# Other orders of column sums, set-asides and gathers, and the first sample's second product in f16, in a two-layer graph kernel

## The chip, the cores and the metric

The kernel runs on all 8 cores of one Trainium2 chip. Each core gets 4 of the 32 samples and works alone; nothing is exchanged between cores. The metric is the device time of the slowest core in microseconds. A core has five engines with queues of their own: PE (TensorE, matrix products into PSUM), DVE (VectorE), ACT (ScalarE), POOL (GpSimd) and SP (here only the queue that issues loads and stores). Each queue runs its instructions in the order in which the program lists them, and waits on semaphores that other queues raise. So an instruction that waits holds back all that is written behind it on its engine.

## The reference, cut to what matters

Per sample, x is a 256 x 1024 matrix (features by nodes).

```python
h = jnp.maximum(_layernorm(x, axis=-1), 0.0)
# _L0_gnn_ref(h, W1 = adj, b1, W2 = adj, b2):
fv = h.mean(axis=1)                      # one value per node
sim = nf[:, :, None] * nf[:, None, :]    # nf = fv / ||fv||: an outer product
_, idx = jax.lax.top_k(sim, 9);  idx = idx[..., 1:]
# A[i, idx[i]] = 1, made symmetric, diagonal 1; rows divided by their sums
g   = relu(A_norm @ (h.T @ W1.T + b1))
out = x + (A_norm @ (g @ W2.T + b2)).T
```

Since `sim` is an outer product, every node has the same neighbours: the 8 "hubs", which are the nodes ranked 2nd to 9th by column sum. For an ordinary node a row of A_norm is its own column and the 8 hub columns, each over 9; for a hub it is the mean over all nodes. So each layer is one 256 x 256 by 256 x 1024 product per sample, plus a vector per sample that comes from the hub columns, and 8 hub columns that are written separately.

## The kernel before

A core holds its 4 samples (n = 0 to 3) in SBUF, each as 2 tiles (k or m = 0, 1) of 128 partitions x 1024 columns. `TILES` lists the 8 tiles as (n, k).

**Normalisation.** For each tile DVE takes `bn_part` twice (statistics of 512 columns) and `bn_end`, ACT takes a square root (`std_dev`), DVE runs `inverse_std`, `newton_a`, `newton_b`, `newton_c`, `shift` on one value per partition, and ACT writes h (`h_tile`). The DVE steps of one tile are laced with the statistics of the next in the loop over `zip(TILES[2:], TILES[3:])`. Into this loop three small steps are laced that carry a bound on the size of layer 1: `bound_largest`, `bound_power`, `bound_inverse`, then PE's `bound_all` (a 128 x 2 product that spreads it over the partitions), then DVE's `bound_copy`, which waits for `bound_all` and releases `scales` on POOL.

**Column sums and ranking.** `colsum(n)` on PE adds the columns of h into PSUM, one row per sample. When all four are done DVE runs `rank` (the 8 hubs of all four samples at once), while ACT copies the sums (`colsum_back`). `doubts` on DVE checks for ties and empty sums; its flags are read by PE's `flag`, late in the program.

**First product.** `gemm1_k0` and `gemm1_k1` are its halves over k. Samples 0 and 1 are taken in f32 from h, samples 2 and 3 in f16 with three terms: h is split into a high and a low half (`h_high`, `h_low`, on POOL and ACT), and high x high, low x high and high x low are added. A product fills one of three PSUM buffers (the last number of a step in `PE_ORDER`); it has to be copied out (`set_aside`, by ACT or DVE) before the buffer is filled again.

**Between the products**, per sample: the 8 hub columns are collected (`gather`, on ACT for sample 0 and on POOL for 1 to 3), DVE forms the bias that they give (`bias1`), ACT applies scale, bias and relu (`g_tile`), ACT or POOL or DVE form the sum over hubs (`excess`, `hub_excess_of_mean`) and the value for hub columns (`hub_value` on DVE for samples 0 and 1, `hub_values` on POOL for 2 and 3). g is split into f16 halves (`g_high`, `g_low`), and the 8 hub columns are then overwritten (`set_hubs`). For sample 0 the kernel before does not split: DVE adds a vector to g in f32 (`add_q`), and `set_hubs_f32` writes 4 columns on ACT and 4 on POOL.

**Second product and output.** `gemm2(n, m)` waits for the hub columns of its sample. Sample 0 is taken in f32 (`PRODUCT2_F32`), the others in f16 with three terms. DVE scales each 512-column piece and adds x (`output`), and SP stores it.

The orders are written by hand: `PE_ORDER` for PE, and at the end of each engine's block the list of its steps.

## Time and profile before

| | |
|---|---|
| median of 3 runs | 73.85 us (73.67 to 74.06) |
| the profiled execution: its time | 73.3 us |
| its span, first to last instruction, slowest core (core 5) | 71.5 us |
| spans of the 8 cores | 70.8 to 71.5 us |
| mean granted TensorE clock of the cores | 0.986 to 1.000 |
| busy in the span: PE, DVE, ACT, POOL | 62.1, 54.6, 47.0, 32.6 us |

All times below are of core 5 and in microseconds from the start of its span. The span is 1.8 us shorter than the execution's time; what lies around it doesn't belong to any instruction. A busy engine is not necessarily the one that sets the end: what counts in each stretch is which wait ends last.

### The profile page before, as it was taken

Reading aid. Unit: us, or ns where it says so; the run is one execution under the profiler, and the core shown is the slowest. Engines: PE = TensorE matmul, PEld = TensorE weight load, DVE = VectorE, ACT = ScalarE, POOL = GpSimd, SP = SyncE. Lnnn points to the kernel's source line nnn. Section 1 sums busy time; section 2 is a strip of 40 time slices with the busy share of each in tenths; the row PEclk is TensorE's granted clock in tenths of the full one; section 3 lists DMA queues with packets and bytes.
Section 4 is the critical chain, followed back from the end, with each engine's and each line's share of the span. In section 5 each row is a group of like instructions: output and inputs, shape, how many; then the busy total and the mean of one; then the engine's idle time right before and its main releaser. Section 6 shows DMA issues by size and latency. Waiting matters only on the chain.

```text
span 71.5 us, 1200 instructions; the slowest of 8 cores (70.8 to 71.5 us)
## 1 busy us (share of the span) xinstructions
PE 62.1 (87%) x306; PEld 32.0 (45%) x306; DVE 54.6 (76%) x164; ACT 47.0 (66%) x91; POOL 32.6 (46%) x98
## 2 busy tenths in 40 slices
PE   1999999869599999999999984999999999999300
PEld 1899874334154333463444422444344444446100
DVE  4785199989999988589084997999999999746600
ACT  1702502868597869899879899999999998000000
POOL 5000000879007999999990044789809631000000
PEclk9999999999999999999999999999999999999995
DMA  0899999995000000000000000000614903977550
GB/s 1 290 132 246 284 339 314 330 300 241 23 0 9 0 0 0 0 0 0 5 5 0 0 0 0 9 0 0 247 46 165 394 32 137 401 305 257 212 167 10
DMA packets 3169, 8.76 MB, mean 123 GB/s; under 512 B 340, under 2 KB 856, under 8 KB 3160
## 3 DMA queue, kind: packets, MB, share of 16 engines
q1 hardware_dynamic: 3008, 8.52, 35.7%
q10 hardware_dynamic: 152, 0.13, 0.6%
q8 instruction: 4, 0.07, 0.4%
q14 instruction: 5, 0.04, 0.2%
HBM read 4.46 MB, written 4.19 MB: 121 GB/s over the span
## 4 chain that ended last, share of the span: by engine, by line
PE 57%; DVE 19%; ACT 9%; issue 5%; POOL 2%; POOLq 0%; DVEq 0%; ACTq 0%
PE ps_ring L1200 32%; PE ps_ring L1173 12%; PE ps_ring L1244 6%; PE ps_cs L1138 6%; DVE stats L772 5%; ACT fv L531 2%; ACT h_f L543 2%; ACT g_f L576 2%; DVE g_f L866 2%; ACT g_f L561 1%; ACT h_split L549 1%; DVE ramp L705 1%; POOL hub_p L326 1%; DVE ident L710 1%; DVE w_raw L728 1%
## 5 line engine op out<-in xcount | busy, mean ns | idle before, releaser
L1200 PE MATMUL ps_ring<-g_split,w_t 128*128 128x512 f16 (+1 forms) x78 | 15.9, 363 | 0.0
L931 DVE SCALAR_TENSOR_TENSOR h_f<-ps_ring,sc,x_sb 128x512 f32<-128x512 f32 (+1 forms) x17 | 11.6, 713 | 2.0 <-PE ps_ring L1200 2.0
L1200 PEld LDWEIGHTS ps_ring<-g_split,w_t 128*128 128x128 f16 x78 | 7.5, 98 | 8.3 <-issue 0.6
L543 ACT ACTIVATE h_f<-x_sb,nmr,rstd 128x1024 f32<-128x1024 f32 x8 | 9.9, 1239 | 1.8 <-DVE nmr L805 1.5
L772 DVE BATCH_NORM_STATS2 stats<-x_sb 128x6 f32<-128x512 f32 x16 | 10.8, 680 | 0.0
L1173 PE MATMUL ps_ring<-h_split,w_t 128*128 128x512 f16 x48 | 10.7, 379 | 0.1
L435 POOL TENSOR_TENSOR h_split<-h_f,h_split 128x1024 f16<-128x1024 f32 x4 | 8.4, 2134 | 0.2
L1200 PE MATMUL ps_ring<-g_f,w_t 128*128 128x512 f32 x16 | 7.1, 597 | 1.3 <-POOL g_f L457 1.3
L920 DVE SCALAR_TENSOR_TENSOR g_split<-g_f,q,g_split 128x1024 f16<-128x1024 f32 x6 | 7.6, 1281 | 0.5 <-ACT g_split L602 0.2
L1173 PE MATMUL ps_ring<-h_f,w_raw 128*128 128x512 f32 x16 | 7.3, 597 | 0.9 <-ACT h_f L543 0.9
L326 POOL COPY hub_p<-g_f 128x2 f32 x24 | 4.9, 258 | 6.2 <-DVE g_f L866 4.8
L537 ACT ACTIVATE std<-meanvar,eps_t 128x1 f32<-128x1 f32 x8 | 2.3, 291 | 8.1 <-DVE meanvar L777 8.1
L1173 PE MATMUL ps_ring<-h_f,w_t 128*128 128x512 f32 x16 | 7.7, 612 | 0.0
L576 ACT ACTIVATE g_f<-g_f,bq,sc 128x1024 f32<-128x1024 f32 x6 | 7.4, 1232 | 0.2 <-DVE bq L857 0.2
L1173 PEld LDWEIGHTS ps_ring<-h_split,w_t 128*128 128x128 f16 x48 | 4.6, 99 | 5.9 <-ACT g_f L561 0.6
L1244 PE MATMUL ps_ring<-ident 128*128 128x128 f32 x30 | 6.0, 380 | 0.1
L1244 PEld LDWEIGHTS ps_ring<-ident 128*128 128x128 f32 x30 | 5.5, 284 | 0.3 <-DVE rows_used L713 0.3
L602 ACT ACTIVATE g_split<-g_f,q 128x1024 f16<-128x1024 f32 x5 | 5.5, 1141 | 0.1
L561 ACT ACTIVATE g_f<-ps_ring 128x1024 f32<-128x1024 f32 x5 | 5.0, 1014 | 0.7 <-PE ps_ring L1173 0.7
L408 POOL TENSOR_SCALAR setup<-setup 128x1 f32<-128x1 f32 x2 | 0.5, 265 | 10.8 <-DVE setup L750 10.8
L1200 PEld LDWEIGHTS ps_ring<-g_f,w_t 128*128 128x128 f32 x16 | 3.0, 190 | 5.1 <-issue 5.1
L468 POOL COPY g_split<-u_split 128x4 f16 x24 | 3.1, 200 | 3.7 <-DVE g_split L920 3.4
(116 smaller groups left out, 89.2 us busy)
## 6 DMA issues: line engine op xcount, KB each, us to landing
...
bias_rows<-b ACTq DMA_DIRECT2D x2, 1.0 KB
```

The costliest lines, as they stand in the source:

```text
L326: ins = copy(hub_p[:, n, :, t:t + 1], g_f32[:, n, :, bass.ds(v, 1)])
L435: pool.tensor_tensor(h_split[:, n, 1, k], h_f32[:, n, k], h_split[:, n, 0, k], ALU.subtract).then_inc(s_hlo[n][k], 1)
L543: nc.scalar.activation(h_f32[:, n, k], x_sb[:, n, k], ACT.Relu, bias=nmr[:, n, k:k + 1], scale=rstd[:, n, k:k + 1], accum_out=h_sum[:, k, ...
L561: nc.scalar.activation(g_f32[:, n, m], unit("gemm1", n, m)[:, :, :].rearrange("p a n -> p (a n)"), ACT.Copy).then_inc(s_aside[n][m], 1)
L576: nc.scalar.activation(g_f32[:, n, m], g_f32[:, n, m], ACT.Relu, bias=bq[:, n, m:m + 1], scale=product1_scale(n, m), accum_out=g_sum[:, n, ...
L602: nc.scalar.activation(g_split[:, n, 0, m], g_f32[:, n, m], ACT.Identity, bias=q8[:, n, m:m + 1]).then_inc(s_ghi[n][m], 1)
L772: c.mark(V.bn_stats(stats[:, n, k, hf], x_sb[:, n, k, hf * HALF:(hf + 1) * HALF]))
L920: V.scalar_tensor_tensor(g_split[:, n, 1, m], g_f32[:, n, m], q8[:, n, m:m + 1], g_split[:, n, 0, m], ALU.add, ALU.subtract).then_inc(s_gl ...
L931: V.scalar_tensor_tensor(result[:, n, m, cols], place(n, m, cols), sc2[:, m:m + 1], x_sb[:, n, m, cols], ALU.mult, ALU.add).then_inc(s_o[n ...
L1173: ins = MM(unit("gemm1", n, m)[:, hf], w[:, m * P:(m + 1) * P], src[:, hf * HALF:(hf + 1) * HALF], start=k == 0 and z == 0, stop=k == KT - ...
L1200: ins = MM(place(n, m, cols), w[:, m * P:(m + 1) * P], src[:, cols], start=z == 0, stop=z == len(terms) - 1)
L1244: MM(ps_ring[2][:, 0, 0:P], ident[:, :], ident[:, :], start=True, stop=True)
```

## The change

Three things change.

PE's order: the column sums of sample 0 are cut into two halves, around `gemm1_k1` of sample 0; `bound_all` stands behind `gemm1_k0(1, 0)` and no longer ahead of all column sums; both halves of the product (1, 1) stand ahead of the column sums of samples 2 and 3; and the products of (2, 0) and (2, 1) follow each other instead of alternating.

The second product of sample 0 is taken in f16 with three terms, like the others. `add_q` and both `set_hubs_f32` go; `g_high(0, 0)`, `g_low(0, 0)` and `g_low(0, 1)` come to DVE, `g_high(0, 1)` comes to ACT, and the hub value of sample 0 is split into f16 halves too (`hub_value_split`, before a part of `hub_value`). Its hub columns are written by ACT (4) and POOL (4).

The other engines' orders: on DVE the small steps of the bound sit inside the laced loop, `row_scale` and `norm(0, 1)` come ahead of `bn_part(1, 0, 0)`, `set_aside(1, 1)` comes to DVE from ACT, `set_aside(2, 1)` stands earlier, and `doubts` stands after the hub value of sample 1. On POOL `add_bias2(1, 0)` comes ahead of `scales`, and the hub columns of sample 0 are written ahead of the gather of sample 2.

```diff
         PE_ORDER = (("warm_early", 8), ("warm", 10), ("weights_raw",), ("bias",), ("warm", 5),
-                    ("gemm1_k0", 0, 0, 0), ("gemm1_k0", 0, 1, 1), ("weights",), ("bound_row",),
-                    ("gemm1_k1", 0, 0, 0), ("gemm1_k1", 0, 1, 1), ("bound_all",), ("colsum", 0),
-                    ("gemm1_k0", 1, 0, 2), ("gemm1_k1", 1, 0, 2), ("colsum", 1),
-                    ("gemm1_k0", 1, 1, 0), ("colsum", 2), ("colsum", 3), ("gemm1_k1", 1, 1, 0), ("sums",),
+                    ("gemm1_k0", 0, 0, 0), ("gemm1_k0", 0, 1, 1), ("weights",), ("bound_row",), ("colsum", 0, 0, 1),
+                    ("gemm1_k1", 0, 0, 0), ("gemm1_k1", 0, 1, 1), ("colsum", 0, 1, KT),
+                    ("gemm1_k0", 1, 0, 2), ("bound_all",), ("gemm1_k1", 1, 0, 2), ("colsum", 1),
+                    ("gemm1_k0", 1, 1, 0), ("gemm1_k1", 1, 1, 0), ("colsum", 2), ("colsum", 3), ("sums",),
...
-        PRODUCT2_F32 = (0,)
+        HUBS_ON_TWO = (0,)
...
-            for k in range(KT):
-                add_bias2(1, k)
+            add_bias2(1, 1)
...
-            hubs += [hub_registers(pool, n) for n in (2, 3)]
+            hubs += [hub_registers(pool, 2)]
+            set_hubs(0, hubs[0])
             gather(pool, pool.tensor_copy, hubs[2], 2)
-            set_hubs_f32(0, hubs[0])
+            hubs += [hub_registers(pool, 3)]
...
-            def set_hubs_f32(n, columns):
+            def set_hubs(n, columns):
...
                 act.wait_ge(s_u[n], 1)
                 for m in range(KT):
-                    act.wait_ge(s_gq[m], 1)
+                    act.wait_ge(s_ghi[n][m], 1)
+                    act.wait_ge(s_glo[n][m], 1)
                 for v in columns[:HUBS_OF_ACT]:
-                    ins = nc.scalar.activation(g_f32[:, n, :, bass.ds(v, 1)],
-                                               u2[:, n].rearrange("p (m o) -> p m o", o=1), ACT.Copy)
+                    ins = nc.scalar.activation(g_split[:, n, :, :, bass.ds(v, 1)], u_split[:, n], ACT.Copy)
...
             set_aside(1, 0)
-            set_aside(1, 1)
             q_values()
...
             g_tile(0, 1)
+            g_high(0, 1)
             g_tile(1, 0)
-            set_hubs_f32(0, hubs0)
+            set_hubs(0, hubs0)
             g_tile(1, 1)
...
-            bn_part(1, 0, 0)
             row_scale()
             norm(0, 1)
+            bn_part(1, 0, 0)
             bn_part(1, 0, 1)
...
                 inverse_std(*tile)
+                if tile == TILES[3]:
+                    bound_power()
                 newton_a(*tile)
+                if tile == TILES[4]:
+                    bound_copy()
                 bn_part(*then, 1)
                 newton_b(*tile)
+                if tile == TILES[3]:
+                    bound_inverse()
...
             rank()
-            doubts()
+            set_aside(1, 1)
             bias1(0)
             excess(0)
             hub_excess_of_mean(0)
-            add_q(0, 0)
+            set_aside(2, 1)
             bias1(1)
-            add_q(0, 1)
+            g_high(0, 0)
+            g_low(0, 0)
             hub_value(0)
-            set_aside(2, 1)
+            g_low(0, 1)
+            hub_value_split(0)
             set_aside(3, 0)
...
             hub_value(1)
+            hub_value_split(1)
+            doubts()
             output(0, 0, (0,))
...
-                if n in PRODUCT2_F32:
-                    terms = [(w_t32[:, k], g_f32[:, n, k]) for k in range(KT)]
-                else:
-                    pe.wait_ge(w_ready, 1 + KT)
-                    terms = [(w_t[:, w, k], g_split[:, n, l, k]) for k in range(KT) for w, l in TERMS]
+                pe.wait_ge(w_ready, 1 + KT)
+                terms = [(w_t[:, w, k], g_split[:, n, l, k]) for k in range(KT) for w, l in TERMS]
```

On PE, from the weights to the last column sum, before (the `ps_cs` rows are column sums, the 128x2 row into `ps_mv` is `bound_all`, the `h_f` rows into `ps_ring` are halves of the first product):

```order
L1128 MATMUL ps_ring<-ident,w_scaled 128x128 x4
L1207 MATMUL ps_mv<-ident,setup 1x128
L1173 MATMUL ps_ring<-h_f,w_raw 128x512 x4
L1212 MATMUL ps_mv<-bound_row,ones 128x2
L1138 MATMUL ps_cs<-h_f,onehot 32x256 x8
L1173 MATMUL ps_ring<-h_f,w_t 128x512 x4
L1138 MATMUL ps_cs<-h_f,onehot 32x256 x8
L1173 MATMUL ps_ring<-h_f,w_t 128x512 x2
L1138 MATMUL ps_cs<-h_f,onehot 32x256 x16
L1173 MATMUL ps_ring<-h_f,w_t 128x512 x2
```

and the same place of the changed kernel:

```order
L1118 MATMUL ps_ring<-ident,w_scaled 128x128 x4
L1195 MATMUL ps_mv<-ident,setup 1x128
L1128 MATMUL ps_cs<-h_f,onehot 32x256 x4
L1164 MATMUL ps_ring<-h_f,w_raw 128x512 x4
L1128 MATMUL ps_cs<-h_f,onehot 32x256 x4
L1164 MATMUL ps_ring<-h_f,w_t 128x512 x2
L1200 MATMUL ps_mv<-bound_row,ones 128x2
L1164 MATMUL ps_ring<-h_f,w_t 128x512 x2
L1128 MATMUL ps_cs<-h_f,onehot 32x256 x8
L1164 MATMUL ps_ring<-h_f,w_t 128x512 x4
L1128 MATMUL ps_cs<-h_f,onehot 32x256 x16
```

`bound_all` has moved behind 4 more column sums and 2 more products; one product of 2 rows has moved ahead of the last column sums.

On DVE, in the pass of the laced loop for tile (2, 0), which is TILES[4], before (`bound_copy` is the COPY from `ps_mv`, `newton_a` the row with `meanvar,nrm`):

```order
L772 BN_STATS stats<-x_sb 128x6
L785 RECIPROCAL nrm<-std 128x1
L790 TENSOR_SCALAR nrm<-meanvar,nrm 128x1
L772 BN_STATS stats<-x_sb 128x6
L795 TENSOR_SCALAR nrm<-nrm 128x1
L777 BN_AGGR meanvar<-stats 128x2
L800 TENSOR_SCALAR rstd<-nrm 128x1
L805 TENSOR_SCALAR nmr<-meanvar,rstd 128x1
L767 COPY setup<-ps_mv 128x2
```

and in the changed kernel:

```order
L765 BN_STATS stats<-x_sb 128x6
L778 RECIPROCAL nrm<-std 128x1
L783 TENSOR_SCALAR nrm<-meanvar,nrm 128x1
L760 COPY setup<-ps_mv 128x2
L765 BN_STATS stats<-x_sb 128x6
L788 TENSOR_SCALAR nrm<-nrm 128x1
L770 BN_AGGR meanvar<-stats 128x2
L793 TENSOR_SCALAR rstd<-nrm 128x1
L798 TENSOR_SCALAR nmr<-meanvar,rstd 128x1
```

The copy stood behind the tile's last step and now stands after `newton_a`, ahead of the second half of the next tile's statistics.

On DVE behind the hub sum of sample 1 (`hub_sum`), up to that of sample 2, before:

```order
L853 TENSOR_REDUCE hub_sum<-hub_p 128x2
L857 TENSOR_SCALAR bq<-hub_sum,sc,b1p 128x1 x2
L906 TENSOR_SCALAR g_f<-g_f,q 128x1024
L890 TENSOR_SCALAR u<-g_sum,d_sum 128x1 x2
L866 COPY g_f<-ps_ring 128x1024 x2
```

and in the changed kernel:

```order
L846 TENSOR_REDUCE hub_sum<-hub_p 128x2
L850 TENSOR_SCALAR bq<-hub_sum,sc,b1p 128x1 x2
L898 TENSOR_SCALAR g_split<-g_f,q 128x1024
L905 SCALAR_TENSOR_TENSOR g_split<-g_f,q,g_split 128x1024
L883 TENSOR_SCALAR u<-g_sum,d_sum 128x1 x2
L905 SCALAR_TENSOR_TENSOR g_split<-g_f,q,g_split 128x1024
L890 CAST u_split<-u 128x2
L891 TENSOR_TENSOR u_split<-u,u_split 128x2
L859 COPY g_f<-ps_ring 128x1024
```

Two full-width `g_low` (SCALAR_TENSOR_TENSOR) and the split of the hub value have come in; one of the two set-asides has moved ahead of this place.

## Rows read from the trace of the kernel before

**Rows 1.** Stretches: length, busy time of each engine (instructions), granted clock, DMA.
```profile
29.30:32.66 3.36, 3.36 (x17) 1.93 (x18) 3.02 (x12) 2.98 (x7) 3.28 (x3) 1.00 0.00 0
32.66:33.84 1.18, 1.04 (x6) 0.31 (x5) 1.15 (x8) 1.18 (x2) 1.18 (x1) 1.00 0.00 0
35.58:37.56 1.98, 1.98 (x11) 0.91 (x10) 1.66 (x8) 1.37 (x2) 1.78 (x9) 1.00 0.01 4
42.60:43.90 1.30, 0.03 (x2) 0.03 (x1) 1.01 (x5) 1.21 (x3) 1.12 (x9) 1.00 0.00 0
47.30:47.95 0.65, 0.65 (x3) 0.30 (x2) 0.58 (x4) 0.65 (x1) 0.65 (x6) 1.00 0.00 0
```

**Rows 2.** Timeline of PE: start, length, instruction, count, [idle before it, releaser].
```profile
14.91 3.67 PE L1173 MATMUL ps_ring<-h_f,w_raw 128*128 128x512 f32 x8 [0.85 <-ACT h_f L543]
19.35 0.38 PE L1212 MATMUL ps_mv<-bound_row,ones 1*128 1x2 f32 x2 [0.78 <-DVE bound_row L763]
...
27.21 2.02 PE L1138 MATMUL ps_cs<-h_f,onehot 128*32 128x256 f32 x32
...
31.79 10.84 PE L1173 MATMUL ps_ring<-h_split,w_t 128*128 128x512 f16 x48
43.90 7.11 PE L1200 MATMUL ps_ring<-g_f,w_t 128*128 128x512 f32 x16 [1.27 <-POOL g_f L457]
50.84 5.34 PE L1200 MATMUL ps_ring<-g_split,w_t 128*128 128x512 f16 x24
...
56.24 10.55 PE L1200 MATMUL ps_ring<-g_split,w_t 128*128 128x512 f16 x54
```

**Rows 3.** Timeline of DVE, in the normalisation.
```profile
12.17 0.15 DVE L785 RECIPROCAL nrm<-std 128x1 f32<-128x1 f32 x1
...
20.06 0.22 DVE L790 TENSOR_SCALAR nrm<-meanvar,nrm 128x1 f32<-128x1 f32 x1
...
26.95 0.21 DVE L805 TENSOR_SCALAR nmr<-meanvar,rstd 128x1 f32<-128x1 f32 x1
```

**Rows 4.** Timeline of ACT.
```profile
11.47 0.29 ACT L537 ACTIVATE std<-meanvar,eps_t 128x1 f32<-128x1 f32 x1 [3.28 <-DVE meanvar L777]
...
28.35 0.19 ACT L543 ACTIVATION_READ_ACCUMULATOR h_f<-x_sb,nmr,rstd 128x1 f32 x1
...
32.31 1.94 ACT L561 ACTIVATE g_f<-ps_ring 128x1024 f32<-128x1024 f32 x2
...
34.61 0.87 ACT L631 ACTIVATE hub_p<-g_f 128x2 f32 x8
...
37.11 1.23 ACT L576 ACTIVATE g_f<-g_f,bq,sc_raw 128x1024 f32<-128x1024 f32 x1
...
41.13 0.47 ACT L586 ACTIVATE g_f<-u 128x2 f32 x4
...
46.48 0.38 ACT L594 ACTIVATE gt<-hub_p,bq,sc 128x8 f32<-128x8 f32 x1
```

**Rows 5.** Timeline of DVE, between the two products.
```profile
40.68 2.35 DVE L866 COPY g_f<-ps_ring 128x1024 f32<-128x1024 f32 x2
43.28 0.17 DVE L853 TENSOR_REDUCE hub_sum<-hub_p 128x2 f32<-128x16 f32 x1 [0.25 <-POOL hub_p L326]
...
43.85 0.75 DVE L913 TENSOR_SCALAR g_split<-g_f,q 128x1024 f16<-128x1024 f32 x1
44.71 2.48 DVE L920 SCALAR_TENSOR_TENSOR g_split<-g_f,q,g_split 128x1024 f16<-128x1024 f32 x2
...
53.13 2.06 DVE L931 SCALAR_TENSOR_TENSOR h_f<-ps_ring,sc,x_sb 128x512 f32<-128x512 f32 x3
```

**Rows 6.** Timeline of POOL, between the two products.
```profile
42.13 1.04 POOL L326 COPY hub_p<-g_f 128x2 f32 x8 [4.77 <-DVE g_f L866]
43.20 0.55 POOL L457 COPY g_f<-u 128x2 f32 x4
...
53.46 1.05 POOL L468 COPY g_split<-u_split 128x4 f16 x8 [1.78 <-DVE g_split L920]
```

More of the change, by code:

```diff
@@ L197, in adjacency_gnn_kernel @@
         s_glo = sem_per_tile("g_lo_ready")
-        s_gq = [sem(f"g_with_q_ready{k}") for k in range(KT)]
         s_u = [sem(f"hub_value_ready{n}") for n in range(B)]
@@ L449, in hub_values @@
                 link(pool.tensor_tensor(u_split[:, n, 1, :, 0], u2[:, n], u_split[:, n, 0, :, 0], ALU.subtract))
-            def set_hubs_f32(n, columns):
-                for m in range(KT):
-                    pool.wait_ge(s_gq[m], 1)
-                pool.wait_ge(s_u[n], 1)
-                for v in columns[HUBS_OF_ACT:]:
-                    ins = pool.tensor_copy(g_f32[:, n, :, bass.ds(v, 1)], u2[:, n].rearrange("p (m o) -> p m o", o=1))
-                ins.then_inc(s_hubset[n], 1)
             def set_hubs(n, columns):
+                if n in HUBS_ON_TWO:
+                    columns = columns[HUBS_OF_ACT:]
                 for m in range(KT):
@@ L578, in g_tile @@
                                      ).then_inc(s_g[n][m], 1)
-            def set_hubs_f32(n, columns):
+            def set_hubs(n, columns):
                 act.wait_ge(s_u[n], 1)
                 for m in range(KT):
-                    act.wait_ge(s_gq[m], 1)
+                    act.wait_ge(s_ghi[n][m], 1)
+                    act.wait_ge(s_glo[n][m], 1)
                 for v in columns[:HUBS_OF_ACT]:
-                    ins = nc.scalar.activation(g_f32[:, n, :, bass.ds(v, 1)],
-                                               u2[:, n].rearrange("p (m o) -> p m o", o=1), ACT.Copy)
+                    ins = nc.scalar.activation(g_split[:, n, :, :, bass.ds(v, 1)], u_split[:, n], ACT.Copy)
                 ins.then_inc(s_hubset[n], 1)
@@ L891, in hub_value, with hub_value_split @@
                                           DEG / N, ALU.add, ALU.mult)
-                    if n not in PRODUCT2_F32:
-                        cu.mark(ins)
-                if n in PRODUCT2_F32:
-                    ins.then_inc(s_u[n], 1)
-                    return
+                    cu.mark(ins)
+            def hub_value_split(n):
                 cu.reach()
@@ L962, in _ @@
                 shift(*tile)
-                if then == TILES[3]:
+                if tile == TILES[2]:
                     bound_largest()
-                if then == TILES[4]:
-                    bound_power()
-                    bound_inverse()
-                if then == TILES[5]:
-                    bound_copy()
             norm(*LAST)
@@ L1130, in weights, with colsum @@
                 ins.then_inc(w_transposed, 1)
-            def colsum(n):
-                for k in range(KT):
+            def colsum(n, first=0, end=KT):
+                for k in range(first, end):
                     pe.wait_ge(s_h[n][k], 1)
@@ L1140, in colsum @@
                                  start=(n == 0 and k == 0), stop=(n == B - 1 and k == KT - 1))
-                ins.then_inc(s_cs, 1)
+                if end == KT:
+                    ins.then_inc(s_cs, 1)
             TERMS = ((0, 0), (1, 0), (0, 1))
@@ L1248, in _ @@
                  "warm": warm, "warm_early": warm_early, "weights": weights, "weights_raw": weights_raw, "bias": bias,
-                 "bound_row": bound_row_of_all, "bound_all": bound_to_all, "flag": flag}[step[0]](*step[1:3])
+                 "bound_row": bound_row_of_all, "bound_all": bound_to_all, "flag": flag}[step[0]](*(step[1:] if step[0] == "colsum" else step[1:3]))
             def any_pe(n):
```

9 lines of the change are left out of this document (2 added, 7 removed), and 2 rows, old and new, of the table PE_ORDER.

## The prediction

> **What bounds the kernel now.** I read the timeline of PE first, since PE is the busiest engine, and looked for the places where it waits. From 43.90 to the end it runs without a gap: the second product of sample 0 in f32 (7.11), that of sample 1 (5.34), then the 54 matmuls of samples 2 and 3 (10.55) [rows 2]. So the end is set by the last moment at which PE had to wait and by what PE does after it. That wait is the 1.27 before 43.90, for POOL's hub columns. Behind it sample 1 starts at 50.84 and sample 2 at 56.24 as soon as PE is free.
>
> Next I asked how near the other engines are behind PE. The hub columns of sample 2 are done at 53.46 + 1.05 = 54.51 [rows 6], and PE sees such columns 0.15 later (43.20 + 0.55 = 43.75, PE at 43.90 [rows 2, 6]): 54.66, against 56.24. So DVE, ACT and POOL have 1.58 of slack at the start of sample 2, and no more. Whatever makes them later than that comes out at the end in full.
>
> Last I read backwards from DVE's ranking. It starts at 29.30 [rows 1], right behind the last column sum (27.21 + 2.02 = 29.23 [rows 2]), which needs the last h tile (ready at 28.35 + 0.19 = 28.54 [rows 4]), which starts off DVE's last shift (26.95 + 0.21 = 27.16 [rows 3]). So up to the ranking it is DVE's laced loop that sets the pace, with PE right beside it.
>
> **Part 1, PE's order and the bound.** A f32 matmul leaves two records in the trace, so 8 records are 4 instructions. A half of a sample's column sums is 8 records of 2.02 / 32, or 0.50. The first half fits into the gap of 0.85 before 14.91 and costs nothing [rows 2]. `norm(0, 1)` started at 12.17, though ACT's root was ready at 11.47 + 0.29 = 11.76; without the half statistics ahead of it, it starts at about 11.8, and what follows (h(0, 1), then PE's product at 14.91) comes 0.35 sooner, at 14.56 [rows 2 to 4]. From there PE now runs, with nothing to wait for: product 3.62 (3.67, the next starts a little before its end), half of the column sums 0.50, half of the product of (1, 0) 1.82, and only then `bound_all`, at 20.50, done at 20.88 by its 0.38 [rows 2]. Before it stood at 19.35.
>
> DVE wants the result earlier than before: `bound_copy` now stands behind `newton_a` of tile (2, 0), which is the instruction at 20.06 that ends at 20.28 [rows 3]. So DVE, which went on at about 20.2, now waits until 20.9, copies (0.07) and goes on about 0.8 late; 0.07 comes back since the copy is gone from the end of the pass. The small bound steps in the loop's gaps make DVE arrive up to 0.2 sooner, which only lengthens the wait. Behind this wait stand all the statistics and shifts of the last tiles, and ACT waits for those. I take **0.74**. The bounds are 0 (PE passes `bound_all` in time) and 1.1 (the 0.35 of `norm(0, 1)` doesn't come).
>
> PE's own order doesn't hide that: it reaches the last half of the column sums at 20.85 + 1.82 + 1.00 + 3.63 + 1.00 + 0.50 = 28.8, and the last h tile is now ready at 29.28. So the ranking starts at 30.04. The product (1, 1) ahead of the column sums brings PE to the split products at about 30.7 instead of 31.79 [rows 2], but nobody waits for these: (2, 0) is done 12 x 0.22 later, at 33.4, and ACT comes for it at 35.3 (below).
>
> **Part 2, between the products.** Prices start to start, since the next instruction begins some 0.07 before an end: set-aside on DVE (2.35 - 0.07) / 2 = 1.14, `g_low` (2.48 - 0.07) / 2 = 1.20, output piece 0.66, `bias1` 43.28 to 43.85 = 0.57, `g_high` to the `g_low` behind it 0.86 [rows 5]; ranking 3.36, `doubts` 1.18, `bias1(0)` with the excess 1.98, hub value with its split 0.65 [rows 1].
>
> ACT: `set_aside(1, 0)` moves from 32.31 to 33.05. Until the gather it took 2.30 to 34.61; without one set-aside (0.92) 1.38, so the gather is at 34.43 and done by 0.87 at 35.30 [rows 4]. DVE: ranking until 33.40, set-aside (1, 1) until 34.54, then a wait for the gather until 35.40 (0.10 behind it, as 35.48 and 35.58 before [rows 1, 4]), `bias1(0)` and excess until 37.38, set-aside (2, 1) until 38.52. This fills the gap in which DVE waited for ACT's g before. Then `bias1(1)` until 39.09, `g_high(0, 0)` until 39.95, `g_low(0, 0)` until 41.15, and hub value, second `g_low` and split, 0.65 + 1.20, until **43.00**. ACT is ahead of that: set-aside until 36.2, two g tiles of 1.23 and a `g_high` at no more than a g tile's price until 39.9 [rows 4].
>
> POOL begins hub columns 0.33 after DVE goes on (53.13 to 53.46 [rows 5, 6]), needs 0.55 for four, and PE follows 0.15 later: **44.03**, against 43.90. So the f16 form gives no earlier start. It is shorter, 24 matmuls in 5.34 instead of 7.11 [rows 2], and PE is free at 49.3 instead of 50.84. That is the gain, if sample 1 is ready.
>
> It isn't. POOL's gather of sample 2 now stands behind the hub columns of sample 0: 43.88 + 1.07 + 0.08, so DVE has `hub_sum(2)` at 45.03, having finished set-aside (3, 0) at 44.14 [rows 5, 6]. Then `bias1` 0.57, `g_high` 0.86, two `g_low` 2.40, a small step 0.20 (the pair of `g_low` lets go at 44.71 + 2.48 - 0.07 = 47.12, the next is at 47.30 [rows 1, 5]), value and split 0.65: 49.71. POOL 0.33 + 1.05, PE 0.15: sample 1 starts at **51.24**, against 50.84. ACT, held at its four hub columns until 43.0 instead of 41.13, runs 1.9 late; its excess of sample 1 (second half at 46.48, done some 0.5 later) comes at 48.9, just when DVE wants it [rows 4].
>
> Then `doubts` until 50.89, output, `bias1(3)`, output 1.89, `g_low`, output, `g_low` 3.06: 55.84. Plus 0.33, 1.05 and 0.15: sample 2 starts at **57.37**, against 56.24. PE is free by 51.24 + 5.34 = 56.6, so DVE is the bound. From there PE runs 10.55 as before; the columns of sample 3 (three outputs 1.98, two `g_low` 2.40, POOL 1.4) are there at 61.6, before PE wants them at 62.6. **Sum: 1.13 later.**
>
> The hub columns of ACT in f16 are not in the trace. By four f32 copies they take 0.47, by the nearest row with more columns 4 x 0.38 = 1.52 [rows 4]. I take 0.47, as they are the same copies with twice the elements; the high end makes the excess of sample 1 late by 1.05 and the end by as much.
>
> **The clock.** PE now idles twice for about 2: from about 42 to 44.03, and from 49.3 to 51.24. The idle 1.27 of the kernel before passed at a granted clock of 1.00, the 2.4 GHz level [rows 1]. I take no loss. The Trainium skill, page "TensorE: Matmul & The Clock Gate", section "HAM oscillation — how this bites in real kernels", says that a pause of PE can make the clock fall, so that the matmuls behind it start at half the rate. No row here shows it after a pause of 2.
>
> **The rivals.**
> A, the forecast: DVE waits for `bound_all`, and DVE's added work sets the start of sample 2. 73.3 + 1.13 = 74.4 in the profile's terms. The profiled execution (73.3) lies 0.55 below the median of the runs (73.85), so in their terms 75.0; the other times are in these terms too.
> B, DVE doesn't wait for `bound_all`: 0.74 less, 74.25. For it: it needs PE to be 0.8 faster than its own prices, which speaks against it.
> C, the other side: DVE keeps up and PE stays the bound, so the shorter product is kept. With PE streaming from 44.03, sample 2 starts at 44.03 + 2 x 5.34 = 54.7 instead of 56.24: 72.3. It holds if the hub columns of sample 1 are done by 49.2 and those of sample 2 by 54.6. For it: DVE idled from 33.84 to 35.58 [rows 1], which new work can fill. Against: the sum above fills it and still comes out 2.7 too late.
> D, the clock falls in a pause: 24 matmuls at half rate are 5.34 longer. If those of sample 0, sample 1 starts at 54.7 and sample 2 at 60.05, 2.7 later than in A: 77.7. If those of sample 1, sample 2 starts at 61.9: 79.5. Against it: the clock of 1.00 in the pause of 1.27 [rows 1, 2].
> E, ACT's columns at their high end: 76.1.
>
> **Chances.** A 0.50 (74.6 to 75.6), B 0.17, C 0.12, E 0.10, D 0.07, the rest 0.04 for errors that cancel. A measurement of this kernel can tell about 0.5%, or 0.37, from no change. Faster (under 73.48): C and a little, 0.13. Same (to 74.22): half of B, the rest and A's lower edge, 0.16. Slower: 0.71. The range 73.7 to 76.3 leaves out C and D, 0.19 in all.
>
> **What would show it.** After the change: DVE idle about 0.8 before the copy from `ps_mv` near 20.9, released by PE; ranking at about 30.0; DVE idle near 44 to 45, released by POOL's gather; the second product's starts at 44.0, 51.2 and 57.4, with PE idle before each; granted clock 1.00. The prediction is wrong if DVE passes 20.2 without a wait, if sample 2 starts by 56.2, or if matmuls of the second product run at half rate.

## The result and the profile after

| | kernel before | changed kernel |
|---|---|---|
| median of 4 runs each | 73.83 us (73.67 to 74.06) | 75.93 us (75.65 to 76.19) |
| ratio to before, 95% interval | | 1.027 (1.023 to 1.030) |
| the profiled execution | 73.3 us | 75.9 us |
| span, slowest core | 71.5 us (core 5) | 74.0 us (core 2) |

The changed kernel is slower by 2.1 us. The rows below are of its core 2. Two rows of the page: busy time by engine, and the granted clock in 40 slices of the span.

```profile
PE 61.3 (83%) x314; PEld 30.2 (41%) x314; DVE 57.4 (78%) x168; ACT 47.5 (64%) x91; POOL 32.2 (44%) x98
...
PEclk9999999999999999999999999999758999999997
```

PE is busy for 0.8 less than before and the span is 2.5 longer, so PE waits more. DVE is busy for 2.8 more. The clock falls at one place.

The timeline of PE, which answers [rows 2]:

```profile
13.45 0.64 PE L1128 MATMUL ps_cs<-h_f,onehot 128*32 128x256 f32 x8
14.02 3.70 PE L1164 MATMUL ps_ring<-h_f,w_raw 128*128 128x512 f32 x8
...
20.13 0.38 PE L1200 MATMUL ps_mv<-bound_row,ones 1*128 1x2 f32 x2
...
28.96 0.64 PE L1128 MATMUL ps_cs<-h_f,onehot 128*32 128x256 f32 x8 [0.47 <-ACT h_f L536]
...
43.93 5.34 PE L1188 MATMUL ps_ring<-g_split,w_t 128*128 128x512 f16 x24 [2.22 <-POOL g_split L460]
51.41 7.03 PE L1188 MATMUL ps_ring<-g_split,w_t 128*128 128x512 f16 x24 [2.14 <-POOL g_split L460]
...
58.49 10.55 PE L1188 MATMUL ps_ring<-g_split,w_t 128*128 128x512 f16 x54
```

Before, PE waited 1.27 once and then ran from 43.90 to the end [rows 2]. Now it waits 2.22 and 2.14. The product of sample 0 takes 5.34 where it took 7.11, but the next one starts 7.48 after it, not 6.94: the gain has become a pause. The product of sample 1 takes 7.03 here.

The timeline of DVE, which answers [rows 3, 5]:

```profile
19.23 0.21 DVE L783 TENSOR_SCALAR nrm<-meanvar,nrm 128x1 f32<-128x1 f32 x1
20.55 0.16 DVE L760 COPY setup<-ps_mv 128x2 f32<-128x2 f32 x1 [1.10 <-PE ps_mv L1200]
...
29.67 0.43 DVE L811 MAX8 best_q<-ps_cs 100x8 f32<-100x256 f32 x1 [1.00 <-PE ps_cs L1128]
...
35.55 0.17 DVE L846 TENSOR_REDUCE hub_sum<-hub_p 128x2 f32<-128x16 f32 x1 [1.32 <-ACT hub_p L623]
...
42.87 1.22 DVE L859 COPY g_f<-ps_ring 128x1024 f32<-128x1024 f32 x1
44.93 0.17 DVE L846 TENSOR_REDUCE hub_sum<-hub_p 128x2 f32<-128x16 f32 x1 [0.85 <-POOL hub_p L325]
...
49.02 0.16 DVE L876 TENSOR_TENSOR d_sum<-q,gt_sum 128x2 f32<-128x2 f32 x1 [0.18 <-ACT gt L587]
```

Four waits: 1.10 for `bound_all`, 1.32 for ACT's gather, 0.85 for POOL's gather of sample 2, and 0.18 for ACT's excess of sample 1.

The timeline of ACT, which answers [rows 4]: the root of tile (0, 1), the gather in two pieces, the hub columns, and the end of the excess of sample 1:

```profile
10.94 0.29 ACT L530 ACTIVATE std<-meanvar,eps_t 128x1 f32<-128x1 f32 x1 [2.11 <-DVE meanvar L770]
...
34.25 0.60 ACT L623 ACTIVATE hub_p<-g_f 128x2 f32 x5
35.05 0.40 ACT L623 ACTIVATE hub_p<-g_f 128x2 f32 x3 [0.20 <-issue]
...
43.07 0.51 ACT L580 ACTIVATE g_split<-u_split 128x4 f16 x4 [1.80 <-DVE u_split L891]
...
48.44 0.38 ACT L587 ACTIVATE gt<-hub_p,bq,sc 128x8 f32<-128x8 f32 x1
```

ACT stands 1.80 at its four hub columns. What is written behind them on ACT is late with them, the excess of sample 1 too.

The timeline of POOL, which answers [rows 6]:

```profile
43.22 0.56 POOL L460 COPY g_split<-u_split 128x4 f16 x4 [7.38 <-DVE u_split L891]
43.78 1.06 POOL L325 COPY hub_p<-g_f 128x2 f32 x8
...
50.21 1.05 POOL L460 COPY g_split<-u_split 128x4 f16 x8 [0.59 <-DVE u_split L891]
```

Stretches of the product of sample 1 (length, busy time of each engine, granted clock, DMA), as in [rows 1]:

```profile
49.30:51.40 2.10, 0.00 (x0) 0.02 (x1) 2.00 (x12) 2.10 (x7) 1.51 (x12) 1.00 0.00 0
51.40:53.20 1.80, 1.79 (x8) 0.81 (x9) 1.76 (x6) 1.80 (x3) 0.89 (x4) 0.86 0.03 9
53.20:55.00 1.80, 1.80 (x6) 0.68 (x5) 1.80 (x3) 1.80 (x3) 0.00 (x0) 0.50 0.67 269
55.00:56.80 1.80, 1.80 (x8) 0.64 (x6) 1.80 (x3) 1.80 (x7) 0.55 (x5) 0.69 0.07 27
56.80:58.50 1.70, 1.70 (x11) 0.64 (x9) 1.70 (x3) 1.70 (x3) 1.54 (x9) 1.00 0.59 241
```

After PE has done nothing for 2.10, the clock is granted at 0.50 (1.2 GHz) for a while inside the product that follows, and comes back before its end. This costs 7.03 - 5.34 = 1.69 of that product. On cores 3 to 7 the same fall lies in the product of sample 0, on cores 0 and 1 in neither.

**One measure for all kernels.** The loads reach the cores at different times, from core to core and execution to execution (the root named next starts between 10.40 and 11.47 on the cores of the kernel before), so starts in different traces can't be subtracted. I count from ACT's root for tile (0, 1) (before 11.47 [rows 4], after 10.94): to DVE's ranking, from there to PE's second product of sample 0, and on to samples 1 and 2. Behind sample 2 PE needs 10.55 in every kernel. The last three stretches agree within 0.03 on all cores of a kernel, where the clock holds; the first is longer on some cores, by up to 0.3 in the kernel before and by 0.4 to 0.5 in the changed kernel and `part1_alone`, so the table shows, for each kernel, a core with a short first stretch and no fall of the clock in sample 1.

| kernel | root to ranking | to sample 0 | to sample 1 | to sample 2 | sum |
|---|---|---|---|---|---|
| before | 17.83 | 14.60 | 6.94 | 5.40 | 44.77 |
| changed | 18.73 | 14.26 | 7.48 | 6.03 | 46.50 |
| part2_alone | 17.82 | 14.73 | 7.48 | 6.03 | 46.06 |
| part1_alone | 18.69 | 13.79 | 6.94 | 5.40 | 44.82 |
| copy_back | 18.05 | 14.26 | 7.48 | 6.03 | 45.82 |
| pauses_filled | 18.73 | 14.26 | 7.48 | 6.03 | 46.50 |
| doubts_in_gap | 18.70 | 14.26 | 7.47 | 5.40 | 45.83 |
| gather_first | 18.73 | 14.26 | 7.49 | 6.03 | 46.51 |
| four_moves | 18.04 | 14.26 | 6.30 | 5.65 | 44.25 |
| swap_on_before | 17.82 | 13.77 | 6.95 | 5.40 | 43.94 |
| moves_filled | 18.05 | 14.26 | 6.30 | 5.64 | 44.25 |

On core 2 of the changed kernel the last stretch is 7.08 instead of 6.03, by the fall of the clock. Averaged over all 8 cores, this fall included, the sum is 44.86 before, 46.82 in the changed kernel and 45.13 in `part1_alone`.

### The profile page after: what moved, and what is told of

The parts are those of the page before. It is cut to its first block, busy times and chain, and to the rows that moved or that the text cites. A ratio compares the mean times of both kernels' runs of the same rounds, so it can differ in the third digit from the quotient of the medians.

```text
span 74.0 us, 1228 instructions; the slowest of 8 cores (73.1 to 74.0 us)
## 1 busy us (share of the span) xinstructions
PE 61.3 (83%) x314; PEld 30.2 (41%) x314; DVE 57.4 (78%) x168; ACT 47.5 (64%) x91; POOL 32.2 (44%) x98
## 4 chain that ended last, share of the span: by engine, by line
PE 42%; DVE 18%; ACT 15%; DMA 8%; issue 7%; POOL 1%; SPq 1%; ACTq 1%; DVEq 0%; POOLq 0%
PE ps_ring L1188 24%; PE ps_ring L1164 12%; DMA adj_sb<-adj 8%; DVE stats L765 4%; ACT h_f L536 3%; ACT g_f L569 3%; ACT g_f L554 3%; PE ps_cs L1128 2%; PE ps_ring L1232 2%; DVE g_split L905 2%; DVE g_f L859 2%; ACT fv L524 2%; POOL g_split L460 1%; ACT h_split L542 1%; SPq L338 1%
## 5 line engine op out<-in xcount | busy, mean ns | idle before, releaser
L1188 PE MATMUL ps_ring<-g_split,w_t 128*128 128x512 f16 (+1 forms) x102 | 22.9, 386 | 4.4 <-POOL g_split L460 4.4
L1188 PEld LDWEIGHTS ps_ring<-g_split,w_t 128*128 128x128 f16 x102 | 10.2, 102 | 16.9 <-issue 7.5
L905 DVE SCALAR_TENSOR_TENSOR g_split<-g_f,q,g_split 128x1024 f16<-128x1024 f32 x8 | 10.1, 1279 | 0.2
L460 POOL COPY g_split<-u_split 128x4 f16 x28 | 3.7, 203 | 11.9 <-DVE u_split L891 8.0
L595 ACT ACTIVATE g_split<-g_f,q 128x1024 f16<-128x1024 f32 x6 | 6.6, 1140 | 0.2
L467 POOL TENSOR_SCALAR x_sb<-x_sb,bias_t 128x1024 f32<-128x1024 f32 x4 | 4.5, 1123 | 1.3 <-ACT h_f L536 1.2
L1128 PE MATMUL ps_cs<-h_f,onehot 128*32 128x256 f32 x64 | 4.5, 387 | 0.5 <-ACT h_f L536 0.5
L859 DVE COPY g_f<-ps_ring 128x1024 f32<-128x1024 f32 x4 | 4.8, 1212 | 0.0
L1232 PE MATMUL ps_ring<-ident 128*128 128x128 f32 x30 | 4.5, 310 | 0.1
L548 ACT ACTIVATE x_sb<-x_sb,bias_t 128x1024 f32<-128x1024 f32 x4 | 4.3, 1134 | 0.0
```

The costliest lines, as they stand in the source:

```text
L595: nc.scalar.activation(g_split[:, n, 0, m], g_f32[:, n, m], ACT.Identity, bias=q8[:, n, m:m + 1]).then_inc(s_ghi[n][m], 1)
L859: V.tensor_copy(g_f32[:, n, m], unit("gemm1", n, m)[:, :, :].rearrange("p a n -> p (a n)")).then_inc(s_aside[n][m], 1)
L905: V.scalar_tensor_tensor(g_split[:, n, 1, m], g_f32[:, n, m], q8[:, n, m:m + 1], g_split[:, n, 0, m], ALU.add, ALU.subtract).then_inc(s_gl ...
L1128: ins = MM(ps_cs[QUAD * q:QUAD * (q + 1), 0:QW], onehot[:, QUAD - n:2 * QUAD - n], h_f32[:, n, k, q * QW:(q + 1) * QW], start=(n == 0 and ...
L1188: ins = MM(place(n, m, cols), w[:, m * P:(m + 1) * P], src[:, cols], start=z == 0, stop=z == len(terms) - 1)
L1232: MM(ps_ring[2][:, 0, 0:P], ident[:, :], ident[:, :], start=True, stop=True)
```

## The experiments

**Which part of the change loses the time.** `part2_alone` has the changed kernel's f16 product and its orders between the products, with PE's order up to the split products (these alternating again) and DVE's laced loop as before. `part1_alone` is the opposite.

```diff
 (part2_alone, against the changed kernel)
-                    ("gemm1_k0", 1, 0, 2), ("bound_all",), ("gemm1_k1", 1, 0, 2), ("colsum", 1),
...
-                    ("gemm1_k0", 2, 0, 1), ("gemm1_k1", 2, 0, 1), ("gemm1_k0", 2, 1, 2), ("gemm1_k1", 2, 1, 2),
+                    ("gemm1_k0", 1, 0, 2), ("gemm1_k1", 1, 0, 2), ("colsum", 1),
...
+                    ("gemm1_k0", 2, 0, 1), ("gemm1_k0", 2, 1, 2), ("gemm1_k1", 2, 0, 1), ("gemm1_k1", 2, 1, 2),
...
-                if tile == TILES[4]:
-                    bound_copy()
```

> The changed kernel with PE's early order and DVE's laced loop put back as they were before the change (column sums, bound_all, row_scale, bound steps); the f16 second product of sample 0 and the orders between the products stay. Theory (DVE's wait for bound_all delays the ranking by some 0.75 to 0.9, and DVE's list sets the start of sample 2): no idle of DVE before bound_copy, the second product's starts some 0.8 sooner after ACT's root of tile (0, 1) than in the changed kernel, and a time of about 75.0 to 75.3. Rival (the early orders are hidden, all of the loss comes from between the products): 75.9, as the changed kernel. Second rival (the early orders gain something else that is lost here): above 75.9.

Measured: 75.51 us against 73.74, ratio 1.024 (1.020 to 1.027). The ranking is where it was, and sample 2 starts 1.29 later all the same: most of the loss is in the second part. The time lies between the two that were expected.

> The kernel before with PE's early order and DVE's laced loop of the change, and nothing else of it. Theory: DVE idles about 1 before bound_copy, the ranking comes about 0.8 later, and since ranking, gather, hub columns and second product follow each other without slack in the kernel before, the end is as much later: 74.5 to 74.8 against 73.85. Rival (the earlier start of the product of tile (0, 1) and PE's lead make up for the wait): 73.8.

Measured: 74.01 us against 73.74, ratio 1.0035 (1.0008 to 1.006). The ranking is 0.86 later, as the wait for `bound_all` demands, and 0.81 of it comes back before sample 0's second product. What gives it back is tried by `swap_on_before`. Five of its cores have the longer first stretch (19.15), and averaged over all cores sample 2 starts 0.27 later, as much as the time rises.

**The wait for `bound_all`.** `copy_back` puts the copy behind the pass of the loop again.

```diff
-                if tile == TILES[4]:
-                    bound_copy()
                 bn_part(*then, 1)
...
                 if tile == TILES[2]:
                     bound_largest()
+                if tile == TILES[4]:
+                    bound_copy()
```

> The changed kernel with bound_copy alone back at the end of its pass of the laced loop, where DVE comes to it about 1.2 later. Theory: DVE's idle before it falls from 1.1 to under 0.2, the ranking comes 0.8 to 0.9 sooner, time about 75.0. Rival (the ranking waits for PE's column sums, not for DVE's statistics): ranking at most 0.3 sooner, time 75.6 to 75.9. Second rival (ACT, POOL or the clock take the gain back between the products): ranking sooner by 0.8, time within 0.3 of 75.9.

Measured: 75.56 us against 73.74, ratio 1.024 (1.020 to 1.028). The ranking comes 0.68 sooner, so the wait cost that much. It doesn't reach 17.83: PE, which now has the whole product (1, 1) to do ahead of the last column sums, runs there without a pause, and DVE waits 1.5 for them instead of 1.00. The time is only 0.2 to 0.4 less than that of the changed kernel: on cores 0 and 4 of its profile the clock falls in sample 1 and takes 1.05 back.

**The pauses and the clock.** `pauses_filled` gives PE 24 small f16 products, whose results nobody reads, ahead of samples 0 and 1.

```diff
-                    ("gemm2", 0, 0, 2), ("gemm2", 0, 1, 0), ("gemm2", 1, 0, 1), ("gemm2", 1, 1, 2),
+                    ("hold", 24), ("gemm2", 0, 0, 2), ("gemm2", 0, 1, 0),
+                    ("hold", 24), ("gemm2", 1, 0, 1), ("gemm2", 1, 1, 2),
...
+            def hold(count):
+                for _ in range(count):
+                    MM(ps_mv[:, 400:400 + 64], w_t[:, 0, 0, 0:P], w_t[:, 0, 0, 0:64], start=True, stop=True)
```

> The changed kernel with 24 small f16 matmuls (64 columns, into an unused corner of PSUM, read by nobody) on PE in each of the two pauses, ahead of sample 0 and ahead of sample 1 of the second product. Theory (a pause of about 2.2 is followed by a stretch at half clock, which costs about 1.0 where it falls into sample 1's product): granted clock 1.00 in both products on all cores, each 5.34 long, sample 2 starts 6.0 to 6.1 after sample 1 on all cores, time about 75.0 to 75.4. Rival (the clock's loss is hidden behind DVE): 75.9. If the small matmuls outlast the pauses, the products start later by as much, which the timeline will show.

Measured: 75.66 us against 73.74, ratio 1.027 (1.023 to 1.030). The timeline of PE, core 2:

```profile
42.06 0.86 PE L1238 MATMUL ps_mv<-w_t 128*128 128x64 f16 x24
44.45 5.34 PE L1189 MATMUL ps_ring<-g_split,w_t 128*128 128x512 f16 x24 [1.53 <-POOL g_split L461]
49.63 0.86 PE L1238 MATMUL ps_mv<-w_t 128*128 128x64 f16 x24
51.93 5.34 PE L1189 MATMUL ps_ring<-g_split,w_t 128*128 128x512 f16 x24 [1.44 <-POOL g_split L461]
...
57.96 10.54 PE L1189 MATMUL ps_ring<-g_split,w_t 128*128 128x512 f16 x54 [0.56 <-POOL g_split L461]
```

With 1.53 and 1.44 of idleness at a time the clock holds: 5.34 for each product on all 8 cores. The time is that of the changed kernel, and the 75.0 to 75.4 that I expected was wrong. `changed_again`, the changed kernel once more, asks the same from the other side.

> The changed kernel once more, unchanged, beside the filled one and the one with the swapped products, on the same chip. Both theories: a ratio of 1.023 to 1.030 to the kernel before. If the core on which the granted clock falls inside sample 1's product is another one this time, or none, and the time is the same within 0.3, the clock is no part of the loss; if the time is 0.5 or more lower with no fall in sample 1 on any core, it is.

Measured: 75.90 us against 73.69, ratio 1.029 (1.026 to 1.033). The timeline of PE on core 4, its slowest:

```profile
44.19 7.03 PE L1188 MATMUL ps_ring<-g_split,w_t 128*128 128x512 f16 x24 [2.22 <-POOL g_split L460]
51.67 5.34 PE L1188 MATMUL ps_ring<-g_split,w_t 128*128 128x512 f16 x24 [0.45 <-POOL g_split L460]
...
57.70 10.54 PE L1188 MATMUL ps_ring<-g_split,w_t 128*128 128x512 f16 x54 [0.57 <-POOL g_split L460]
```

No core has the fall in sample 1 here, five have it in sample 0. There it costs nothing: the product ends 1.69 later and the pause behind it is 0.45 instead of 2.14, because the next start hangs on POOL's columns. The median is that of the first measurement, and this execution took 75.56, against 75.91 for the one above whose slowest core has the fall in sample 1. So the clock is a consequence of the pauses, and no more than some 0.3 of the loss.

**What holds sample 1 and sample 2.** `doubts_in_gap` moves `doubts` from behind the hub value of sample 1 into the 1.32 in which DVE waits for ACT's gather.

```diff
             set_aside(1, 1)
+            doubts()
             bias1(0)
...
             hub_value_split(1)
-            doubts()
```

> The changed kernel with doubts (1.1 to 1.2 of DVE, read only by the flag step) moved up from behind the hub value of sample 1 to behind set_aside(1, 1), where DVE idles 1.3 for ACT's gather. Theory (between the products DVE's list sets the start of sample 2, and not PE): nothing changes up to the start of sample 1, then the hub columns of sample 2 are ready 1.1 sooner, PE has no pause ahead of sample 2, and sample 2 starts 5.4 after sample 1 instead of 6.0; time 0.5 to 0.7 less than the changed kernel, 75.2 to 75.4. Where the clock falls within sample 1's product the gain is 0. Rival (the stores or PE set the end): 75.9.

Measured: 76.01 us against 74.19, ratio 1.026 (1.021 to 1.030). The timeline of DVE, core 2:

```profile
35.70 0.17 DVE L846 TENSOR_REDUCE hub_sum<-hub_p 128x2 f32<-128x16 f32 x1 [0.21 <-ACT hub_p L623]
```

DVE's wait for the gather is 0.21 instead of 1.32, sample 2 follows sample 1 after 5.40 with no pause, 0.63 sooner than in the changed kernel. In the time this does not show: the changed kernel's ratio of 1.027 lies inside the interval, and its lower end, 1.021, is a gain of 0.4.

`gather_first` puts POOL's gather of sample 2 ahead of its hub columns of sample 0.

```diff
+            gather(pool, pool.tensor_copy, hubs[2], 2)
             set_hubs(0, hubs[0])
-            gather(pool, pool.tensor_copy, hubs[2], 2)
```

> The changed kernel with POOL's gather of sample 2 back ahead of its hub columns of sample 0. Theory: DVE's idle of 0.85 ahead of hub_sum(2) goes, but DVE then waits as much longer for ACT's excess of sample 1, since ACT stands at its four hub columns of sample 0 until DVE's split; sample 1 starts at most 0.2 sooner, time 75.7 to 75.9. Rival (POOL's order is what makes sample 1 late): sample 1 starts 0.85 sooner, time about 75.1 to 75.3.

Measured: 76.67 us against 74.19, ratio 1.032 (1.027 to 1.037). The timeline of DVE, core 6:

```profile
51.21 0.16 DVE L876 TENSOR_TENSOR d_sum<-q,gt_sum 128x2 f32<-128x2 f32 x1 [1.12 <-ACT gt L587]
```

The wait of 0.85 for POOL is gone and a wait of 1.12 for ACT's excess of sample 1 stands in its place; sample 1 still starts 7.49 after sample 0. Two waits lay side by side, and taking away the nearer one shows the other. That the time is higher than the changed kernel's has no counterpart in these stretches; in the profiled execution the loads came late on the slowest core (the root at 13.13), and the clock fell in sample 1 on two others.

`four_moves` does both, `copy_back` too, and puts ACT's excess of sample 1 ahead of its hub columns of sample 0:

```diff
             g_tile(1, 0)
+            excess(1)
             set_hubs(0, hubs0)
...
             g_tile(2, 0)
-            excess(1)
             g_tile(2, 1)
```

> The changed kernel with four moves at once: bound_copy back at the end of its pass, doubts behind set_aside(1, 1), POOL's gather of sample 2 ahead of its hub columns of sample 0, and ACT's excess of sample 1 ahead of its hub columns of sample 0, where ACT idles 1.8. Theory (the f16 form pays once DVE, POOL and ACT don't wait for each other): ranking 0.5 to 0.9 sooner, the pause ahead of sample 1 falls from 2.1 to about 1, none ahead of sample 2; sample 2 starts some 2.5 sooner than in the changed kernel, time 72.4 to 73.2, below the kernel before. Rival (DVE's added work alone is too much): not below 73.7.

Measured: 74.22 us against 74.19, ratio 1.0005 (0.997 to 1.004). The timeline of PE, and of DVE, core 5:

```profile
44.51 5.34 PE L1188 MATMUL ps_ring<-g_split,w_t 128*128 128x512 f16 x24 [2.21 <-POOL g_split L460]
50.81 5.34 PE L1188 MATMUL ps_ring<-g_split,w_t 128*128 128x512 f16 x24 [0.96 <-POOL g_split L460]
56.46 10.53 PE L1188 MATMUL ps_ring<-g_split,w_t 128*128 128x512 f16 x54 [0.18 <-POOL g_split L460]
```

```profile
51.87 1.28 DVE L905 SCALAR_TENSOR_TENSOR g_split<-g_f,q,g_split 128x1024 f16<-128x1024 f32 x1 [0.64 <-ACT g_split L595]
```

Sample 1 now follows after 6.30 instead of 7.48, sample 2 after 5.65 instead of 6.03, and the ranking comes 0.69 sooner: 2.25 in all, and the whole loss is recovered. So it lay in these waits, those between the products and that for `bound_all`. But I had expected more (72.4 to 73.2), and the kernel doesn't pass the one before, though its sample 2 starts 0.52 sooner from the root.

**Where the 0.52 went.** Two tries, neither as hoped. `moves_filled` adds the small products of `pauses_filled` to `four_moves` (24 and 12), since its clock fell on three cores.

> The kernel of the four moves, with 24 and 12 small f16 matmuls in PE's pauses ahead of the second products of samples 0 and 1 (their sums are not read). In the kernel of the four moves sample 2 started 0.5 sooner than in the kernel before, seen from ACT's root of tile (0, 1), and yet the time was the same; on cores 4, 6 and 7 the granted clock had fallen to half after the pause. Theory 1: this fall kept back the rest. Then no second product takes more than 5.34 at 24 matmuls on any core, sample 2 starts about 44.3 behind the root on all of them, and the time is 0.3 to 0.8 less, 73.4 to 73.9, a ratio of 0.993 or less. Theory 2: the fall was absorbed there too, and what is missing lies outside PE's products (when the loads come, what follows the last product). Then the clock holds and the time stays where it was, a ratio of 0.997 to 1.003.

Measured: 73.69 us against 73.69, ratio 1.0007 (0.997 to 1.004). The clock holds in the second products of all cores, and nothing is gained. The stretch from DVE's last output to the end of the span is 4.90 on average over the cores of the profiled execution, against 4.30 in that of the kernel before. The stores, kernel before (KB each, us from issue to landing):

```profile
out<-h_f SPq DMA_DIRECT2D x3, 256.0 KB, 2.8
out<-h_f SPq DMA_DIRECT2D x1, 128.0 KB, 2.7
out<-h_f ACTq DMA_DIRECT2D x1, 128.0 KB, 2.9
```

and in `moves_filled`:

```profile
out<-h_f SPq DMA_DIRECT2D x3, 256.0 KB, 3.4
out<-h_f SPq DMA_DIRECT2D x1, 128.0 KB, 3.5
out<-h_f ACTq DMA_DIRECT2D x1, 128.0 KB, 4.7
```

From issue to landing the last store takes 1.8 longer on this core (4.2 against 3.0 on average over the cores), so I looked for the gain in the stores at the end. I took the crowd for stores of samples 0 and 1 that are still being written, and left these out in `half_stored`:

```diff
                     for z, cols in enumerate(stored):
+                        if n < 2:
+                            continue
                         stores += 1
```

> The kernel of the four moves with filled pauses, and the stores of samples 0 and 1 left out (those of samples 2 and 3 remain), so half of the output is not written. Theory: in the four-move kernels the last products start 0.5 sooner than in the kernel before, and the half microsecond is lost behind DVE's last output, since DVE's outputs come closer together and the stores of all samples are still being written then: from DVE's last output to the end of the span 4.9 on average over the cores, against 4.3 before, with the last store taking 4.7 against 2.9. Without the earlier stores this stretch falls to 4.3 or less, sample 2 starts at 44.25 as before, and the time is 73.2 or less, a ratio of 0.993 or less. Rival: the stretch belongs to the last stores themselves, and other stores are written by then. Then it stays at 4.7 to 5.0 and the ratio at 0.997 to 1.003.

Measured: 73.63 us against 73.64, ratio 0.999 (0.996 to 1.002), though only half of the output is stored. The stretch at the end is 4.53 on average, more than half of the way back, but the last store still takes 4.4 on the slowest core and the time doesn't move. My reason falls: the stores of samples 0 and 1 aren't what keeps the 0.52. The DMA share over the last products, core 3 of `half_stored`:

```profile
62.00:64.00 2.00, 2.00 (x11) 0.89 (x10) 1.88 (x3) 0.00 (x0) 0.00 (x0) 1.00 0.90 360
64.00:66.00 2.00, 1.97 (x16) 1.27 (x13) 1.30 (x3) 0.00 (x0) 0.00 (x0) 1.00 1.06 383
```

The DMA engines are about full there with the stores of samples 2 and 3 alone. One could put this down to DVE's outputs of sample 2, which come closer together: in `moves_filled` four run back to back from 61.18, where the kernel before has waits for PE between them. But in `swap_on_before`, below, they are spaced as in the kernel before, and the last store of its slowest core takes about as long:

```profile
out<-h_f ACTq DMA_DIRECT2D x1, 128.0 KB, 4.3
```

Nor is the end the only place that differs: ACT's root comes 0.39 later from the start of the span in the profile of `moves_filled` than in that of the kernel before (11.20 against 10.81 on average over the cores), ahead of all that was moved. And the remainder isn't special to the four moves: by the times and the sums of the table, the eight kernels with the f16 product of sample 0 are 0.2 to 0.8 slower than their stretches say, the others 0.2 at most; falls of the clock in sample 1 can be a part of this in some. Where the 0.52 goes stays open. Spreading the stores of a core wasn't tried, nor whether the stores of several cores meet.

**One line of the change that gains.** `swap_on_before` is the kernel before with nothing but the order of the split products, (2, 0), (2, 0), (2, 1), (2, 1).

```diff
-                    ("gemm1_k0", 2, 0, 1), ("gemm1_k0", 2, 1, 2), ("gemm1_k1", 2, 0, 1), ("gemm1_k1", 2, 1, 2),
+                    ("gemm1_k0", 2, 0, 1), ("gemm1_k1", 2, 0, 1), ("gemm1_k0", 2, 1, 2), ("gemm1_k1", 2, 1, 2),
```

> The kernel before with one thing of the change alone: the four half products of samples (2, 0) and (2, 1) in the order (2, 0), (2, 0), (2, 1), (2, 1) instead of alternating. Theory (in the kernel before ACT waits 0.71 for PE ahead of its set-aside of (2, 0), and everything up to the second product follows from that without slack): that wait goes, the second product starts 0.5 to 0.7 sooner, time 73.1 to 73.3. Rival (the set-aside of (2, 1) or POOL's gather of sample 1 holds the same steps): 73.7.

Measured: 73.54 us against 74.19, ratio 0.990 (0.987 to 0.994). The timeline of ACT, core 3:

```profile
34.84 0.87 ACT L631 ACTIVATE hub_p<-g_f 128x2 f32 x8
35.60 1.03 ACT L561 ACTIVATE g_f<-ps_ring 128x1024 f32<-128x1024 f32 x1
```

and of PE:

```profile
43.31 7.11 PE L1200 MATMUL ps_ring<-g_f,w_t 128*128 128x512 f32 x16 [0.77 <-POOL g_f L457]
50.25 5.34 PE L1200 MATMUL ps_ring<-g_split,w_t 128*128 128x512 f16 x24
55.65 10.55 PE L1200 MATMUL ps_ring<-g_split,w_t 128*128 128x512 f16 x54
```

In the kernel before, ACT's set-aside of (2, 0) came 1.58 after its gather's start, having waited 0.71 for PE:

```profile
36.19 1.02 ACT L561 ACTIVATE g_f<-ps_ring 128x1024 f32<-128x1024 f32 x1 [0.71 <-PE ps_ring L1173]
```

Now it comes 0.76 after it and waits for nothing, since PE finishes (2, 0) before it begins (2, 1). DVE's wait for ACT's g, and all that follows, comes 0.8 sooner. A second measurement:

> The kernel before with nothing but the order (2, 0), (2, 0), (2, 1), (2, 1) of the split products, a second time. It was faster than both kernels by 1.0% once. If this was the order, the ratio is 0.987 to 0.994 again, with the pause ahead of sample 0's second product at about 0.8; if it was the chip, the ratio goes back to 0.997 to 1.003.

Measured: 72.73 us against 73.69, ratio 0.986 (0.983 to 0.989). This version beats both kernels, by 1.0 and 1.4% of the kernel before.

## Why the prediction was right, and what it mis-sized

Direction and range held, and so did the mechanism of the forecast, DVE's waits and a second product that is shorter but no sooner fed: 75.0 forecast, 75.93 measured, within 73.7 to 76.3. Of the rise of 2.1, 1.15 had been forecast. The 75.93 lies above the 74.6 to 75.6 that I gave A itself; that the range holds it is owed to the room for E, whose mechanism did not come, and so is luck in part. In the stretches of the table the forecast was 1.13 and the measured rise is 1.73:

| stretch | before | forecast | measured | missed by |
|---|---|---|---|---|
| root to ranking | 17.83 | 18.57 | 18.73 | 0.16 |
| ranking to sample 0 | 14.60 | 13.99 | 14.26 | 0.27 |
| sample 0 to 1 | 6.94 | 7.21 | 7.48 | 0.27 |
| sample 1 to 2 | 5.40 | 6.13 | 6.03 | -0.10 |

**The wait for `bound_all`** is there, 1.10 where I had 0.8 (the ranking 0.90 later where I took 0.74). On the core shown the first half of the column sums costs nothing, as I had it: the product (0, 1) starts 3.08 after the root, for 3.09 in the sum. From there PE needs 6.11 to `bound_all`, for 5.94: 0.57 for the second half of the column sums where I had 0.50, the rest in the products around it. DVE arrives 0.2 sooner, which only lengthens the wait. On cores 0, 1, 6 and 7 the first half does cost: there PE begins its first product only 1.2 to 1.4 ahead of the root, not 1.56, has no gap left that takes this in, starts (0, 1) 3.31 to 3.50 after the root, and DVE waits 1.33 to 1.52. That is their longer first stretch. `copy_back` puts 0.68 on the wait alone.

**ACT's gather** was mis-sized: 0.87 from [rows 4], 1.20 measured, from 34.25 to 35.45, with 0.20 of "issue" between its copies. In the kernel before it began 1.95 after DVE had gone on from the ranking (32.66 to 34.61 [rows 1, 4]), now 1.22 after (33.03 to 34.25). My reading is that ACT comes so early that it still has to fetch the last indices; no run separates it. I had DVE's start behind it at 35.40 with a ranking 0.37 later; counted from the ranking it is 5.88 instead of 5.36.

**The wait for POOL's gather of sample 2** came as forecast: 0.85 for 0.9. **ACT's excess** was forecast as "just when DVE wants it"; it was 0.18 late, and `gather_first` shows that it would have been the bound by itself. The rest of that stretch's 0.27 is spread over small steps. **Sample 1 to 2** was forecast within 0.10; DVE is the bound there, as `doubts_in_gap` shows.

**The clock** is the step that failed in kind, and one of my three signs of being wrong, second products at half rate, came for a part of them. I took no loss, from a pause of 1.27 at a clock of 1.00; after pauses of 2.1 to 2.2 it fell on six of eight cores. The Trainium skill, page "TensorE: Matmul & The Clock Gate", section "HAM oscillation — how this bites in real kernels", says that pauses of PE can do this. The trace agrees, with 0.50 granted in one stretch, though after pauses that are shorter than those of the page's example. But the price wasn't that of rival D, which slowed the whole product by 5.34: a fall costs 1.69, and the next pause takes it in when it hits sample 0. `pauses_filled` and `changed_again` show that it is not the main part of the loss.

**The rivals.** B falls: DVE does wait. C falls: the columns of sample 1 were due at 49.2 and came at 51.3. It says rightly where the gain would have been, and `four_moves` goes half of the way there (6.30, with 5.34 as PE's own need). E falls: ACT's four hub columns in f16 take 0.51, next to the low end of 0.47. Of the remaining 0.4 between 1.73 and 2.1, a part is in the cores that the table leaves out: averaged over all, with the one fall of the clock in sample 1, the stretches rise by 1.96. What the rest is, the runs don't show; `changed_again`, with no fall in sample 1, rises by 2.2.

What I had not seen as a term of its own is the swapped product order. The sum had it, with (2, 0) done at 33.4 and ACT coming for it at 35.3, but under "nobody waits for these": that ACT had waited 0.71 there in the kernel before, and that the order is worth 0.8 alone, I didn't say. It masks most of the wait for `bound_all`: in `part1_alone` they net to 0.05 in the stretches of the table and to 0.27 in the average over the cores and in the time.
